# The first chunk of a fused Mamba and mixture-of-experts kernel, written as a program of its own

**Profile.** The page is one execution under the profiler, slowest core; times in us unless marked ns, Lnnn a source line. Parts: engine busy times, 40 slices in busy tenths (PEclk is TensorE's granted clock), DMA queues, the critical chain, the costliest instruction groups (busy, mean ns, idle before and its releaser), DMA issues.

```text
span 1165.7 us, 10797 instructions
## 1 busy us (share of the span) xinstructions
PE 994.7 (85%) x2400; PEld 436.6 (37%) x2400; DVE 933.8 (80%) x1247; ACT 399.8 (34%) x645; POOL 639.2 (55%) x530
## 2 busy tenths in 40 slices
PE   6765677766998997977989987969999999999997
PEld 3422222332433433532433432623333345444443
DVE  4479999989999989789999989699999976333433
ACT  2353446242444652142444642143333322111111
POOL 0056978637867867257877867069888850000000
PEclk9777999888999998997999999989999999999999
DMA  4021112043554452332544542334565532434432
GB/s 150 1 66 54 59 59 70 6 122 113 136 139 136 131 161 71 119 95 98 150 126 127 161 135 90 96 108 141 153 167 149 166 112 69 137 120 135 126 122 68
DMA packets 84496, 129.44 MB, mean 111 GB/s; under 512 B 11740, under 2 KB 32860, under 8 KB 84324
## 3 DMA queue, kind: packets, MB, share of 16 engines
q1 hardware_dynamic: 84144, 128.41, 37.1%
q10 hardware_dynamic: 308, 0.54, 0.2%
HBM read 126.01 MB, written 2.90 MB: 111 GB/s over the span
## 4 chain that ended last, share of the span: by engine, by line
DVE 36%; PE 31%; issue 9%; ACT 2%; DVEq 1%; ACTq 0%
DVE states L896 11%; PE bank L1205 9%; PE bank L1194 8%; DVE d_bu L881 8%; PE bank L1183 7%; DVE bank L913 4%; DVE inter L923 3%; DVE act L904 3%; PE bank L1241 2%; ACT bank L588 1%; PE bank L1154 1%; DVE bank L832 1%; DVE dt L862 1%; PE bank L1178 1%; DVE z_gate L802 1%
## 5 line engine op out<-in xcount | busy, mean ns | idle before, releaser
L470 POOL TENSOR_TENSOR prod<-states,c_repl 128x512 f32<-128x512 f32 x256 | 354.0, 1388 | 215.6 <-DVE states L896 214.6
L896 DVE TENSOR_TENSOR_SCAN states<-bank,carry,d_bu 128x512 f32<-128x512 f32 x248 | 313.3, 1276 | 29.7 <-DVE d_bu L881 14.5
L588 ACT ACTIVATE bank<-dt,a_neg 128x512 f32<-128x512 f32 x256 | 176.2, 690 | 395.1 <-DVE states L896 394.9
L1194 PE MATMUL bank<-h_moe,w_gu 128*128 128x512 f32 x512 | 258.1, 628 | 57.9 <-DVE bank L913 57.7
L1183 PE MATMUL bank<-h_moe,w_gu 128*128 128x512 f32 x512 | 251.2, 614 | 9.8 <-issue 7.5
L479 POOL TENSOR_TENSOR y<-y,prod 128x512 f32<-128x512 f32 x192 | 245.7, 1280 | 17.5 <-ACT y L652 1.5
L1205 PE MATMUL bank<-inter,w_down 128*128 128x512 f32 (+1 forms) x528 | 248.3, 593 | 1.4 <-DVE inter L923 1.4
L1194 PEld LDWEIGHTS bank<-h_moe,w_gu 128*128 128x128 f32 x512 | 95.2, 195 | 203.5 <-DVE bank L913 105.2
L602 ACT ACTIVATE act<-bank 128x512 f32<-128x512 f32 x132 | 77.1, 584 | 229.6 <-PE bank L1183 206.8
L1183 PEld LDWEIGHTS bank<-h_moe,w_gu 128*128 128x128 f32 x512 | 97.6, 198 | 143.4 <-issue 126.6
L913 DVE TENSOR_TENSOR bank<-act,bank 128x512 f32<-128x512 f32 x132 | 91.8, 696 | 70.5 <-PE bank L1194 59.9
(11 more groups left out here) (129 smaller groups left out, 649.5 us busy)
## 6 DMA issues: line engine op xcount, KB each, us to landing
w_gu<-pair_w SPq DMA_DIRECT2D x132, 256.0 KB, 2.7
w_rep<-w_scratch SPq DMA_DIRECT2D x264, 128.0 KB, 3.0
w_down<-pair_w SPq DMA_DIRECT2D x132, 128.0 KB, 2.5
b_rep<-bc_scratch SPq DMA_DIRECT2D x64, 256.0 KB, 4.0
c_repl<-bc_scratch SPq DMA_DIRECT2D x64, 256.0 KB, 4.5
x_tok<-x_in SPq DMA_DIRECT2D x4, 512.0 KB, 3.5
out_dram<-x_mid SPq DMA_DIRECT2D x4, 512.0 KB, 3.1
w_in<-in_proj SPq DMA_DIRECT2D x1, 1024.0 KB, 6.7
```

The costliest lines, as they stand in the source:

```text
L470: nc.gpsimd.tensor_tensor(prod[:, r, e, :], states[:, hf, d, :], c_repl[:, hf, :], ALU.mult).then_inc(prod_done[hf], 1)
L588: nc.scalar.activation(da_bank(p, i, e)[:], dt[p % 2][:, d, :], ACT.Exp, scale=a_neg[:, d, bass.ds(i * HALVES + c // 2, 1)]).then_inc(da_r ...
L896: v.tensor_tensor_scan(states[:, hf, d, :], da_bank(p, i, e)[:], d_input[:, e, :], carry[:, d, bass.ds(i * HALVES + hf, 1)], ALU.mult, ALU ...
L1194: last = mm(up_ps[:], w_gu[:, s, k * 2 * P + P:(k + 1) * 2 * P], h_moe[:, k, :], start=(k == 0), stop=(k == KH - 1))
```

**Starting point.**

- time, median of 3: 1167.91 us
- profiled execution: 1167.74 us, span 1165.7 us
- granted TensorE clock, mean: 0.942
- busy: TensorE, VectorE, ScalarE, GpSimd: 994.7, 933.8, 399.8, 639.2 us

**Task.**

```python
mod = (silu(c) @ wmod).reshape(1, 6, 1, -1)          # c: 1x256, wmod: 256x1536
sa, ca, ga, sb, cb, gb = (mod[:, i] for i in range(6))
ga = (2 * (ga >= 0) - 1) * maximum(abs(ga), 0.25)    # gb the same
h = layernorm(x) * (1 + ca) + sa
u, gate = split(h @ in_proj_w.T)                     # 512 channels each
u = silu(causal_conv(u, conv_w, 4 taps) + conv_b)
dt_r, Bm, Cm = split(u @ x_proj_w.T, [128, 144])     # 128, 16 and 16 columns
dt = softplus(dt_r @ dt_proj_w.T + dt_proj_b)        # 512 channels
A = -exp(A_log)
for t in range(2048):                                # state: 512 channels x 16
    state = exp(dt[t] * A) * state + (dt[t] * u[t]) * Bm[t]
    y[t] = state @ Cm[t]
x = x + ga * (((y + u * D) * silu(gate)) @ out_proj_w.T)
h = layernorm(x) * (1 + cb) + sb
x = x + gb * moe(h)                                  # 64 experts, top 8, and a shared one
```

**Patch.** The loops that ran the pieces of chunk 0 give way to a function first_chunk on ScalarE, VectorE and TensorE. Each of the four in-projection blocks has a bank of its own (6, 7, 2, 3), as later has each block of dt; the two projections of u are summed in banks 4 and 5 block by block as u arrives, with the modulation matmuls between them. In softplus the base max(x, 0) and, for the first two blocks, the series for small values are formed by VectorE instead of ScalarE, and the first half is finished ahead of the second. The load of x is issued ahead of the condition and its weights. The memset of w_tok moves to the start, and the copy of the modulation columns starts at SB. ScalarE's first decays wait for the first half of dt alone. Later chunks keep their code. The diff, with parts that only rename or adjust a count left out:

```diff
@@ -177,12 +177,15 @@
-            return (8 + b, 9 + b, 10 + b, 11 + b, 12 + b) if c == 0 else \
-                (8 + 2 * b, 9 + 2 * b, 9 + 2 * b, 10 + 2 * b, 10 + 2 * b)
+            return 8 + 2 * b, 9 + 2 * b, 9 + 2 * b, 10 + 2 * b, 10 + 2 * b
...
+            if index < PIECES:
+                b = (index - KH) % DB if index < KH + DB else index - KH - DB - 1
+                return bank[(6, 7, 2, 3)[b]] if KH <= index < KH + DB or KH + DB < index < PIECES - 1 \
+                    else bank[5 if index in (1, PIECES - 1) else 4]
             if index < ROUND + PIECES:
...
@@ -318,10 +322,10 @@
+            sp.dma_start(x_tok[0][:], x_in[0:T, :].rearrange("(t p) h -> p t h", p=P)).then_inc(x_arrived, 16)
             sp.dma_start(c_col[:], cond).then_inc(cond_in, 16)
...
                 sp.dma_start(wmod_sb(k)[:, 0:2 * H], wmod[:, k, 0:2 * H]).then_inc(cond_in, 16)
-            sp.dma_start(x_tok[0][:], x_in[0:T, :].rearrange("(t p) h -> p t h", p=P)).then_inc(x_arrived, 16)
             for dst, src in [(w_conv, conv_w), (b_conv, conv_b), (w_in, in_proj)]:
...
@@ -338,7 +342,7 @@
             def write_bc(c):
-                sp.wait_ge(piece_read, reads(c * ROUND + PIECES))
+                sp.wait_ge(piece_read, KH + 2 if c == 0 else reads(c * ROUND + PIECES))
                 sp.dma_start(bc_dram[c % 2], bc_low[:]).then_inc(bc_written, 16)
...
@@ -624,12 +628,53 @@
-            for k in range(QUARTERS):
-                if k == 16:
-
-                    sca.wait_ge(weights_in, NLOAD)
-                    nc.scalar.activation(a_neg[:], a_neg[:], ACT.Exp).then_inc(a_ready, 1)
-                pre_piece(0, k)
+            def first_chunk():
+                def take_conv(b):
+                    ps = piece_bank(KH + b)
+                    sca.wait_ge(piece_ready, KH + b + 1)
+                    if b == 0:
+                        sca.wait_ge(hist_saved, 1)
+                    nc.scalar.activation(u_raw[:, b, TAPS - 1:], ps[:], ACT.Copy).then_inc(u_raw_ready, 1)
+                    sca.wait_ge(u_raw_ready, b + 1)
+                    nc.scalar.activation(ps[:], ps[:], ACT.Identity, bias=b_conv[:, b:b + 1],
+                                         scale=w_conv[:, b, TAPS - 1:TAPS]).then_inc(tap_ready, 1)
+                def tanh_u(b):
+                    sca.wait_ge(conv_ready, b + 1)
+                    nc.scalar.activation(tmp_b[:, b, :], piece_bank(KH + b)[:], ACT.Tanh).then_inc(u_th_ready, 1)
+                for kh in range(KH):
+                    sca.wait_ge(piece_ready, kh + 1)
+                    modulate(h_attn, piece_bank(kh), CA, SA, kh, piece_read)
+                take_conv(0)
+                take_conv(1)
+                sca.wait_ge(weights_in, NLOAD)
+                nc.scalar.activation(a_neg[:], a_neg[:], ACT.Exp).then_inc(a_ready, 1)
+                for b in range(2, DB):
+                    tanh_u(b - 2)
+                    take_conv(b)
+                tanh_u(DB - 2)
+                tanh_u(DB - 1)
+                sca.wait_ge(piece_ready, KH + DB + 1)
+                nc.scalar.activation(dt_low[:], piece_bank(KH + DB)[:], ACT.Copy).then_inc(piece_read, 1)
+                sca.wait_ge(piece_ready, KH + DB + 2)
+                nc.scalar.activation(bc_low[:], piece_bank(PIECES - 1)[0:2 * N, :], ACT.Copy).then_inc(piece_read, 1)
+                for b in range(DB):
+                    sca.wait_ge(piece_ready, KH + DB + 2 + b + 1)
+                    nc.scalar.activation(tmp_a[:, b, :], piece_bank(KH + DB + 1 + b)[:], ACT.Abs,
+                                         bias=b_dt[:, b:b + 1]).then_inc(piece_read, 1)
+                    sca.wait_ge(piece_read, KH + 2 + b + 1)
+                    nc.scalar.activation(tmp_a[:, b, :], tmp_a[:, b, :], ACT.Exp, scale=-1.0).then_inc(e_ready, 1)
+                sca.wait_ge(e_ready, DB)
+                nc.scalar.activation(tmp_b[:, 0:2, :], tmp_a[:, 0:2, :], ACT.Ln, bias=1.0).then_inc(log_ready, 1)
+                for b in range(2, DB):
+                    nc.scalar.activation(tmp_c[:, b, :], tmp_a[:, b, :], ACT.Square, scale=3.0 ** -0.5,
+                                         bias=root_bias[:]).then_inc(series_ready, 1)
+                nc.scalar.activation(tmp_b[:, 2:4, :], tmp_a[:, 2:4, :], ACT.Ln, bias=1.0).then_inc(log_ready, 1)
+            first_chunk()
             sca.wait_ge(setup_done, 1)
...
@@ -639,6 +684,8 @@
                     if scan:
+                        if p == 0 and i == 0 and c == 1:
+                            sca.wait_ge(dt_ready, 2)
                         decay(p, i, c, 0)
...
@@ -660,7 +707,7 @@
                 if scan:
-                    sca.wait_ge(dt_ready, (p + 1) * 2)
+                    sca.wait_ge(dt_ready, (p + 1) * 2 if p > 0 else 1)
                     if moe:
...
@@ -768,14 +816,13 @@
-                step(v.memset(w_tok[:], 0.0))
                 dve.wait_ge(a_ready, 1)
...
                 dve.wait_ge(mod_ready, 2)
-                step(v.tensor_copy(mod_col[:, GA * KH:], gate_ps[0][:, GA * KH:6 * KH]))
+                step(v.tensor_copy(mod_col[:, SB * KH:], gate_ps[0][:, SB * KH:6 * KH]))
                 step(v.tensor_copy(ga_row[:, 0, :], gate_ps[1][:, 0:H]))
...
@@ -1001,13 +1047,79 @@
+            def first_chunk():
+                def conv(b):
+                    dve.wait_ge(tap_ready, b + 1)
+                    ps = piece_bank(KH + b)
+                    for tap in range(TAPS - 1):
+                        ins = v.scalar_tensor_tensor(ps[:], u_raw[:, b, tap:tap + T], w_conv[:, b, tap:tap + 1],
+                                                     ps[:], ALU.mult, ALU.add)
+                        if tap < TAPS - 2:
+                            pre_step(ins)
+                            pre_sync()
+                        else:
+                            ins.then_inc(conv_ready, 1)
+                def silu(b):
+                    dve.wait_ge(u_th_ready, b + 1)
+                    v.scalar_tensor_tensor(u[:, b, :], tmp_b[:, b, :], 1.0, piece_bank(KH + b)[:], ALU.add, ALU.mult) \
+                        .then_inc(u_ready, 1)
+                def base(b):
+                    dve.wait_ge(piece_read, KH + 2 + b + 1)
+                    v.tensor_scalar(dt[0][:, b, :], piece_bank(KH + DB + 1 + b)[:], b_dt[:, b:b + 1], 0.0,
+                                    ALU.add, ALU.max).then_inc(dt_based, 1)
+                def softplus(half, log):
+                    blocks = slice(2 * half, 2 * half + 2)
+                    dve.wait_ge(log_ready, log)
+                    pre_sync()
+                    pre_step(v.copy_predicated(tmp_b[:, blocks, :], small_e[:, blocks, :], tmp_c[:, blocks, :]))
+                    dve.wait_ge(dt_based, 2 * half + 2)
+                    pre_sync()
+                    v.tensor_tensor(dt[0][:, blocks, :], dt[0][:, blocks, :], tmp_b[:, blocks, :], ALU.add) \
+                        .then_inc(dt_ready, 1)
+                dve.wait_ge(dve_setup_steps, 4)
+                v.tensor_copy(u_raw[:, :, 0:TAPS - 1], u_raw[:, :, T:T + TAPS - 1]).then_inc(hist_saved, 1)
+                dve.wait_ge(x_arrived, 16)
+                norm_stats(pre_step, pre_sync, x_tok[0])
+                norm_root(pre_step, pre_sync)
+                norm_apply(x_tok[0], xn_ready)
+                setup_attention()
+                conv(0)
+                conv(1)
+                for b in range(2, DB):
+                    silu(b - 2)
+                    conv(b)
+                silu(DB - 2)
+                silu(DB - 1)
+                setup_rest()
+                base(0)
+                base(1)
+                first, second = slice(0, 2), slice(2, 4)
+                dve.wait_ge(e_ready, 2)
+                pre_step(v.tensor_scalar(small_e[:, first, :], tmp_a[:, first, :], TINY, None, ALU.is_lt))
+                pre_step(v.tensor_scalar(tmp_c[:, first, :], tmp_a[:, first, :], 1.0 / 3.0, -0.5, ALU.mult, ALU.add))
+                pre_sync()
+                pre_step(v.tensor_tensor(tmp_c[:, first, :], tmp_c[:, first, :], tmp_a[:, first, :], ALU.mult))
+                pre_sync()
+                pre_step(v.scalar_tensor_tensor(tmp_c[:, first, :], tmp_c[:, first, :], 1.0, tmp_a[:, first, :],
+                                                ALU.add, ALU.mult))
+                base(2)
+                base(3)
+                softplus(0, 1)
+                dve.wait_ge(series_ready, 2)
+                pre_step(v.tensor_scalar(small_e[:, second, :], tmp_a[:, second, :], TINY, None, ALU.is_lt))
+                pre_step(v.scalar_tensor_tensor(tmp_c[:, second, :], tmp_c[:, second, :], 13.0 / 16.0,
+                                                tmp_a[:, second, :], ALU.add, ALU.mult))
+                softplus(1, 2)
             setup()
-            for k in range(QUARTERS):
-                pre_piece(0, k)
-                if k == 4:
-                    setup_attention()
-                elif k == 16:
-                    setup_rest()
+            first_chunk()
```

(60 more changed lines are left out.)

**Effect.** Faster: a run takes 1.5% less time than it did.

The changed kernel takes 1148.41 us (median of 4 runs, 1147.92 to 1149.31) against 1167.78 us before (4 runs). The ratio is 0.9845, with a 95% interval of 0.9827 to 0.9863. The forecast was 1156 us, in a range of 1150 to 1163: the direction held, the size did not.

A forecast was written before the change was run, and what follows sets the result against it. The path to the first scan (75.71 us), with engines mostly waiting on each other, was taken as the bound. Start, convolution, projection and softplus put it at 61 to 67 us, likeliest gain 12 us: 1156 us, range 1150 to 1163.

The forecast's parts named there:

- All later work hangs on the first scan: First scan, starting at 75.71 us: later work passes a stage with VectorE busy 19.9 of 20 us, so gains stay almost whole.
- The start was to lose 2 us: Start: weights land behind x, about 7.80 us instead of 4.83; transposes move from 13.6 to about 15.7 us.
- The last u was put at about 33.5 us: Convolution: with four banks VectorE runs through its 11.7 us of steps; last u near 33.5 us instead of 41.5.
- 16.2 us of waits on the shared banks: Convolution before the change: two shared banks spread VectorE's 11.7 us of steps over 22 us, with 16.2 us of waits.
- dt_low was put at 40 us at full clock: Projection formed as u arrives: dt_low from 50.10 to about 40 us at full clock, 46 if TensorE stays near 0.56 to 0.59.
- the row modulation ahead of the last block: Projection: the row modulation, about 4 us, stands ahead of the last block's projections.
- 61 us against 67 for the first scan: TensorE's clock: first scan at about 61 us at full, 67 at half; 9 to 15 us gained, 12 in the likeliest mixture.
- Softplus was put at 13 us: From dt_low to the end of the first half of dt: about 13 us instead of 19.0, with ScalarE losing six operations.
- The second half was to cost 2 us more: Second half of softplus: about 2 us more ahead of the first scan.
- The rival: Idle start drops TensorE's clock, fillers double, queue stays at half, VectorE's setup delays softplus: about 1170 us; no separate chance given.

**Why the forecast had the direction right and the size wrong.**

The main cause of the 19.4 us: two shared banks of PSUM, the memory that TensorE writes into, made it wait for u twice in the first chunk, 4.96 and 4.44 us at a stretch. Within each wait the granted clock fell to 0.50, and the work behind it ran at half clock: block 2 of the in-projection from 24.7 us to about 27.7, and then all that came from 32.6 to about 48.2, which is block 3, the late modulation and most of the u projection. A bank for each block takes away the waits and, with them, the half clock. With the kernel before left as it was and TensorE merely kept at work in its waits, the first scan started 10.1 us sooner and the kernel took 1159.64 us instead of 1167.88. With two shared banks put back into the changed kernel it took 1159.51 us instead of 1148.41. With shared banks and the clock kept full by fillers (matmuls whose result nobody reads) it took 1157.61 us, 9.2 us more than the changed kernel; about 1 us of that is a later start in its profiled execution, so at full clock the waits alone are worth about 8 us in the changed program. The shares overlap, as the clock is lost through the waits, and are not to be added up.

Stage by stage, in us from the start or from the line above, where dt_low is ScalarE's copy of the first projection of u and the halves of dt are what softplus makes of it:

| | before | before, with fillers | changed |
|---|---|---|---|
| last u | 41.54 | 38.39 | 31.76 |
| to dt_low | 8.56 | 3.29 | 4.48 |
| to the first half of dt | 18.96 | 17.26 | 12.34 |
| to the first scan | 6.65 | 6.65 | 7.96 |
| first scan at | 75.71 | 65.59 | 56.54 |

The first step, fillers alone, gives 10.1 us. The second, 9.0 us more, is 6.6 by the last u and 4.9 in softplus, less 1.3 in its second half and less 1.2 up to dt_low. So projecting u as it arrives, with the modulation in between, did not bring dt_low closer to the last u than the old arrangement does at full clock.

One stretch at half clock is not explained by a long wait. The projection of B and C in the kernel before, at 58.14 us, ran in part at 0.50 and took 5.32 us, though TensorE had not been idle for longer than 1.30 us since the dt projection began; with fillers earlier on, the same matmuls behind the same three gaps ran at 1.00 and took 3.62. Why is not settled. It is the 1.7 us by which softplus's first half came sooner with fillers.

The Trainium skill, page "TensorE: Matmul & The Clock Gate", section "HAM oscillation — how this bites in real kernels", says that a wait between bursts puts TensorE back to half clock and that the next burst then starts slow. The trace agrees: behind 4.96 us of idleness a block took 3.47 us, behind fillers 1.98. In the changed kernel the same came back where it costs nothing: TensorE sat idle for 5.36 us up to 46.18 us, and the next eight matmuls took 5.37 us at a clock of 0.55 to 0.60, while the first scan waited for VectorE and GpSimd.

The forecast was 1156 us, in a range of 1150 to 1163; 1148.41 us were measured. Point by point, in the order of the forecast:

- All later work hangs on the first scan, so a gain ahead of it should stay almost whole: right. The first scan moved by 19.17 us, the end by 19.37.
- The start was to lose 2 us to the new order of loads: mis-sized. The weights landed at 6.67 us and not at about 7.8, and in-projection began 0.67 us later than before. With the load of x put back behind the weights it began 1.76 us sooner, two blocks took 1.7 us longer at a lower clock (0.50 from 16 to 18 us), and the first scan moved by 0.13 us. Since the start varies by up to 1.1 us between profiled executions of kernels that load x first, neither the 0.67 nor the 1.76 us is a clean price of the order.
- The last u was put at about 33.5 us: it came at 31.76. From the first in-projection on, the sum of VectorE's own work was right; the difference is mostly the start, 1.3 us. The forecast laid 16.2 us of waits on the shared banks; 5.64 of them lie ahead of the first tap step, as 6.34 do in the changed kernel, and the banks' part was 10.6. The sum did not use that number.
- dt_low was put at 40 us at full clock: it came at 36.24. The wrong term is the row modulation ahead of the last block, put at 4 us in a sum that was called one at full clock; at half clock, in the kernel before, the same matmuls take about 3.6. It took 1.86 us (33.33 to 35.19). A pair of its one-column matmuls follows the next after 0.22 us at full clock and after 0.43 at half. That it stands on the path at all was right: placed ahead of the projections it let dt_low come 1.7 us sooner, and the kernel took 1146.80 us, which by itself is within the spread of the runs.
- The step that failed outright is the clock. It was taken for something between full and half, 61 us against 67 for the first scan, and the middle was forecast. But the half clock of the kernel before had a visible cause, its idle stretches of about 5 us, and the change removes just these. From 16 to 46 us the changed kernel was granted 1.00 throughout, and up to the end of the dt projection at 40.8 us TensorE was never idle for longer than 1.62 us. The first scan came at 56.54 us, and the half-clock share that was mixed in is 3 us of the miss.
- Softplus was put at 13 us from dt_low to the first half of dt: it took 12.3 (36.24 to 48.58), against 19.0 before. Of the 6.6 us, 1.7 came with the clock (the kernel before with fillers needed 17.3, since its B and C projection ran at full clock), and 4.6 with the work moved to VectorE: with softplus put back alone it took 16.9. The second half was to cost 2 us more ahead of the first scan: it took 1.3 more than before (7.96 us against 6.65) and 2.2 more than with softplus put back (5.81). That kernel took 1150.63 us, so this part of the change is worth 2.2 us in all. The 0.8 us between 6.65 and 5.81 go with a term that the forecast did not have: before, the first scan waited 1.05 us for ScalarE's decays, which needed both halves of dt; now they need only the first, and the scan waits for VectorE. That was read from the traces and not tested alone.
- The sum at full clock was 61 us for the first scan, 4.5 us too many: 1.7 up to the last u, 2.0 from there to dt_low, 0.7 in the first half of softplus and 0.7 in the second, less the 0.65 us by which 61 falls short of its own terms (40 + 13 + 6.65 + 2 = 61.65). With the 3 us for the clock that is 7.5 of the 7.6 us by which 1156 missed. Neither part alone would have put the time below 1150: both had to go the same way.
- The rival, in which idle time at the start drops the clock and all of it queues at half, did not come about. The clock did fall to 0.50 from 10 to 14 us, but the fillers ahead of the transposes took 3.57 us as before, and the clock was back at 1.00 by 16 us, ahead of the first dense block. VectorE's setup behind the row modulation ended at 39.33 us, before the exponentials of softplus that VectorE needs next were there, at 40.86, so it held nothing up.

**What to carry to other kernels.**

When a stage shows TensorE at half clock, look in the timeline for the wait ahead of it, and ask whether the change removes that wait; if it does, price every TensorE term of the stage at full clock, with durations taken from a stretch that ran at full clock, and add what a late TensorE had held up in its queue. A test that costs little is to fill the wait with matmuls nobody reads: it tells what of a stage is order and what is clock before anything is rebuilt. Work that is moved into a gap must be over before the gap's end: here 1.9 us of modulation, put ahead of the last block, held up the path for 1.7.

**What the runs showed of the hardware that was not expected.**

In the kernel before, the profile shows a granted clock of 1.00 from 8 to 14 us, but the eight filler matmuls that start at 9.50 us took 3.57 us together, 0.45 each. The same matmul took 0.22 when twenty of them ran in 4.48 us from 19.73 us on, in the kernel before with fillers put into its waits. So in the first stretch of this launch, up to about 13 us, a clock column of 1.00 did not mean full speed; the duration of a matmul of known size did tell. In the changed kernel the same eight, also 3.57 us long, carry 0.50. How far the column can be trusted elsewhere was not tried.

The second one: one-column matmuls whose weights are 128x128 also slow down with the clock. The median of their weight loads was 333 ns in the kernel before, and 192 ns in the changed one, where those from 27.5 us on, at a clock of 1.00, took 186 to 192 ns.
